# One block of edge groups per expert unit in a graph network's first stage

**Profiler page.** How to read it: one execution, slowest core, us unless ns; L and a number is a source line. 1 busy time by engine, 2 the same in 40 slices (tenths; PEclk the granted TensorE clock), 3 DMA queues, 4 the chain that set the end, 5 groups by cost and what they waited for, 6 DMA issues and landing times. The chain is left out here.

```text
span 6614.0 us, 87522 instructions
## 1 busy us (share of the span) xinstructions
PE 4241.7 (64%) x21671; PEld 3074.2 (46%) x21671; DVE 3630.0 (55%) x11687; ACT 1792.6 (27%) x5364; POOL 2907.1 (44%) x3028
## 2 busy tenths in 40 slices
PE   5354178888888888846655556664666666666660
PEld 4132155555555555524434344453555555555550
DVE  6674244544544445556666666674455555555557
ACT  0011022222222224423333333332333323333330
POOL 0255645555554100035555555503554554555550
PEclk9976588999999898866676776676777777777775
DMA  0203111111111000033233333302111111111115
GB/s 5 62 25 92 34 31 29 34 34 28 35 32 24 13 10 17 17 95 84 83 83 84 85 84 84 83 13 45 19 19 19 19 19 19 19 19 20 19 20 199
DMA packets 220265, 290.08 MB, mean 44 GB/s; under 512 B 75664, under 2 KB 173294, under 8 KB 219232
## 3 DMA queue, kind: packets, MB, share of 16 engines
q0 software_dynamic: 105648, 176.35, 11.8%
q1 hardware_dynamic: 114480, 112.07, 5.2%
HBM read 239.58 MB, written 48.63 MB: 44 GB/s over the span
## 5 line engine op out<-in xcount | busy, mean ns | idle before, releaser
L1047 POOL DMA_INDIRECT rtr_rows<-tabr,rtr_ix x1076 | 1017.3, 945 | 939.3 <-ACT rtr_ix L1061 630.3
L1688 POOL DMA_INDIRECT st_rows<-tab,graph_gsrc x880 | 865.6, 984 | 742.0 <-PE st_pe L1711 469.6
L1047 POOL DMA_INDIRECT gate_rows<-tab,gate_ix x884 | 837.8, 948 | 632.7 <-ACT gate_ix L1061 377.2
L1254 PE MATMUL gate_po<-gate_rows,gate_hot 128*128 128x264 f32 x1760 | 773.8, 587 | 123.5 <-DVE gate_rows L1166 78.0
L2503 PE MATMUL rtr_px<-all_XT,rtr_w 128*128 (+1 forms) x3136 | 578.4, 355 | 33.3 <-issue 32.0
L1201 DVE TENSOR_TENSOR gat_sum<-gat_sum,gate_po 128x264 f32 x880 | 375.7, 427 | 385.1 <-PE gate_po L1254 162.2
L2503 PEld LDWEIGHTS rtr_px<-all_XT,rtr_w 128*128 128x128 f32 x3136 | 552.7, 266 | 69.6 <-issue 62.4
L2514 PE MATMUL rtr_px<-rtr_w,rtr_hid 128*128 128x256 f32 x1568 | 491.7, 442 | 139.6 <-issue 138.3
L2028 DVE TENSOR_TENSOR st_acc<-st_acc,st_pe 128x65 f32 x880 | 195.8, 223 | 694.1 <-PE st_pe L1711 407.8
L1943 ACT ACTIVATE st_h<-st_ph,st_shift,st_scale 128x448 f32<-128x448 f32 x448 | 323.1, 723 | 888.7 <-PE st_ph L1799 794.3
L1254 PEld LDWEIGHTS gate_po<-gate_rows,gate_hot 128*128 128x128 f32 x1760 | 448.6, 282 | 227.2 <-issue 154.2
(11 more groups left out here) (409 smaller groups left out, 7508.5 us busy)
## 6 DMA issues: line engine op xcount, KB each, us to landing
ydram<-rtr_y SPq DMA_DIRECT2D x196, 128.0 KB
exp_ya<-ydram SPq DMA_DIRECT2D x7, 2688.0 KB
rtr_rows<-tabr,rtr_ix POOLq DMA_INDIRECT x1076
gate_rows<-tab,gate_ix POOLq DMA_INDIRECT x884
st_rows<-tab,graph_gsrc POOLq DMA_INDIRECT x880
tab<-kv_tabt SPq DMA_DIRECT2D x7, 924.0 KB, 4.2
gat_sum<-tab SPq DMA_DIRECT2D x1, 6468.0 KB
xtd<-kv_xt SPq DMA_DIRECT2D x49, 128.0 KB, 1.7
```

The lines of the kernel that those rows point to most:

```text
L1047: g.indirect_dma_start(rowsb[:, b, u, 0:ROW], None, table, bass.IndirectOffsetOnAxis(ix[:, b, u:u + 1], 0)).then_inc(s_rows[b], 16)
L1254: t.matmul(bank(b, u), one, w, start=True, stop=True).then_inc(s_sum, 1)
L1688: g.indirect_dma_start(self.rows[:, b, u, :], None, self.R.tab0, bass.IndirectOffsetOnAxis(self.R.gsrc[:, t:t + 1], 0)).then_inc(self.s_ro ...
```

**Timings so far.**

| | before |
|---|---|
| median of 3 runs | 6616.57 us |
| profiled execution, time | 6615.73 us |
| profiled execution, span | 6614.0 us |
| TensorE (PE) busy in the span | 4241.7 us, 64% |
| VectorE (DVE) busy | 3630.0 us, 55% |
| GpSimd (POOL) busy | 2907.1 us, 44% |
| PE busy, 1500 to 1700 us (inside Stage1) | 173.71 of 200 us, clock 0.95 |
| DVE busy, 1500 to 1700 us | 88.17 of 200 us |

**Reference program.**

```python
def _L0_gnn_ref(features, src, dst, W_gcn, b_gcn, W_out, b_out):
    ...
    x = features * norm_src @ W_gcn
    msg = x[src]
    agg = jax.ops.segment_sum(msg, dst, num_segments=n)
    h = agg * norm_dst + b_gcn
    h = jax.nn.relu(h)
    return h @ W_out + b_out

def _L0_ffn_ref(x, Wr, br, W1, b1, g1, be1, m1, v1, W2, b2, g2, be2, m2, v2, Wo, bo):
    ...
    h = jnp.einsum('bfd,edh->bfeh', x, W1) + b1
    h = jax.nn.relu(_bn(h, g1, be1, m1, v1))
    h = jnp.einsum('bfeh,ehk->bfek', h, W2) + b2
    h = jax.nn.relu(_bn(h, g2, be2, m2, v2))
    y = jnp.einsum('bfeh,ehd->bfed', h, Wo) + bo
    return jnp.einsum('bfed,fe->bfd', y, w)

x = x + _L0_gnn_ref(xn, ...) + _L0_mix_ref(xn[None], ...)[0]
x = x + _L0_ffn_ref(_layernorm(x, axis=-1)[None], ...)[0]
```

**Patch.** One block of edges per unit.

Function `share(u, k)` gave the k-th quarter of the groups of unit u; now it gives all of them for k = 2 and none for the other three. Share 2 is the one between the next expert's first layer and the output products; on VectorE it stands right before the piece of the sort. The number of groups done before a chunk's sums are collected is named in a new way and stays the same in substance: all groups of the units before.

```diff
     @classmethod
     def share(cls, u, k):
 
-        lo, hi = cls.groups(u)
-        return range(lo + (hi - lo) * k // 4, lo + (hi - lo) * (k + 1) // 4)
+        return range(*cls.groups(u)) if k == 2 else range(0)
 ...
                 if e == 6 and more:
-                    gather_sums(c + 1, self.share(unit, 0).stop)
+                    gather_sums(c + 1, self.groups(unit)[0])
```

**After the run.** Change in run time: +7.3%.

The kernel after takes 7109.24 us (median of 10 runs, 7084.89 to 7134.27) against 6617.18 us for the kernel before in the same comparison (10 runs): a ratio of 1.0735, 95% interval 1.0711 to 1.0759. Forecast were 6728 us.

A forecast was written before the change was run, and what follows sets the result against it. TensorE sets the pace, except where it waits for VectorE's first weighing with both output buffers full. Terms of 85, 26, minus 15 and 15 us gave +111 us: 6728 us, 8 times in 10 between 6675 and 6785.

The forecast's parts named there:

- Putting groups together saves TensorE no work: On TensorE: a lone group of edges costs 0.39 us from its start to the next, so grouping saves nothing.
- The first weighing comes 4.6 us later, so sorting units lose 3.4 us, 85 us in all: In 25 sorting units, additions ahead of the sort delay VectorE's weighing 4.6 us, less 1.2 us of TensorE's edge work.
- New waits may leave the products behind them slow: On TensorE: products following new waits may run slow (12 took 4.54 us); given no size in the sum.
- Experts 6 and 7 let TensorE through sooner: Strongest opposing case: sort pieces seldom end the wait and VectorE's queue is freer there; about 6590 us, no separate chance.

**Why the prediction was wrong.**

The direction was right, slower, but the size was not: forecast were 6728 us (6675 to 6785), measured 7109.24 us, 492 us above the kernel before where 111 us were forecast.

**The main cause, missed.** The four groups of edges of a unit now free their row buffers within 5 us, and GpSimd refills them in one unbroken run of 16 gathers, 20 us long. Deep in such a run TensorE's semaphore updates come out late, so the engines that wait for TensorE start late. Of the updates whose matmul ended from the 5th gather of a run on, 75% were over 1 us late (the median delay is 2.71 us); of the others, 4%. VectorE's and ScalarE's own updates were never over 0.02 us late. In the units these two engines sat idle for 592.1 us with nothing in the records that could have released them, 116.5 us before the change. Three runs on the chip show it from both sides. With the new order kept and 3 us of small memsets put behind every four gathers the kernel took 6786.31 us, 1.0228 times the kernel before in place of 1.0735, and no run was longer than four. With the new order kept and the refills tied to TensorE's progress through the unit it took 6825.51 us. With the old order kept and the refills bunched into runs of 16 it took 6908.32 us, 295 us above the kernel before, and TensorE never waited for the data of a gather there. So the runs of gathers cost some 320 us of the 492 (7109.24 less 6786.31, or 5.1 of the 7.4 points). What is left with the runs broken is about 150 us (6786.31 less 6632.62, the kernel before beside it): mostly the order of the edges, with some part of the pauses in it, which no run takes apart.

**The step that failed.** The prediction's sum went by what the block does to VectorE's queue before the first weighing, and by TensorE's turns. It followed VectorE's queue and TensorE's, and never asked what the block does to the third engine. GpSimd was not the bottleneck, its gathers had about 30 us per unit before (1377.19 us for 46 units) and need 20, and so no term stood for it: some 320 us were put at nothing. But the moment at which the block frees buffers sets when the gathers run and how densely.

**"Putting groups together saves TensorE no work": true, but it also costs.** The prediction priced the block at 0.39 us of TensorE per group. TensorE may be only two groups ahead of VectorE's additions, and an addition with its one-hot takes 1.72 us (start to start of two groups' additions in the kernel after, 1758.69 to 1760.41) against 0.56 us for the matmuls. So in a block of four TensorE waits twice, some 1.2 us each, in units with and without sort. With the runs broken that wait is 117.7 us over the units; before it did not occur.

**"The first weighing comes 4.6 us later, so sorting units lose 3.4 us, 85 us in all": counted in the wrong place.** TensorE's wait for the weighing hardly grew once the runs were broken, 139.0 us for 134.5 us. That TensorE now waits in the block instead, beside VectorE, is the likely reason; no run shows it. As a sum for the order, 111 us forecast against about 150 us measured, it was near, but by luck: the 85 us stood at a wait that grew by 4.5 us, and the waits that did grow had no term.

**"New waits may leave the products behind them slow": true, and left out of the sum.** The same matmuls of units 1 to 46 are busy 1161.15 us before, at a granted clock of 0.92, and 1237.77 us at 0.86 with the runs broken, 77 us more. In the kernel after they take 1304.64 us at 0.82.

**"Experts 6 and 7 let TensorE through sooner": true, but small.** The wait for normalised rows fell from 31.1 us to 1.9 us with the runs broken.

What stays open is why long runs of gathers hold TensorE's signals. It is not the bytes: with rows of 28 bytes instead of 392 the kernel took 7136.48 us (one run). It is not the place beside the output products alone, since the pauses left them there. The number of gathers or descriptors in a stretch is what is left; what they share with TensorE's signals was not found, nor with SyncE, whose seven loads took 15.79 us in such a run for 4.95 us before the change.

**What to carry to other kernels.**

When work is gathered into one block, list every buffer that the block frees and ask which engine will refill them all at once; a transfer engine with slack on average can still do harm in bursts. If a profile shows "remote" waits behind TensorE while GpSimd issues indirect DMAs without a gap, break the run: put a few microseconds of other work behind every four gathers, or tie the refills to progress elsewhere in the unit (both measured here). And a producer that may be only two buffers ahead loses time in any block longer than two, even if the busy times add up to the same.

**What the runs showed of the hardware that was not expected.**

With 16 gathers in most runs (one every 1.25 us) VectorE and ScalarE waited "remote" for 592.1 us over 46 units; with a pause of 3.5 us behind every four (1501.25 to 1504.79) for 49.2 us. In runs of four 8% of TensorE's updates were over 1 us late (30 of 382). With the gathers bunched and the old order kept, ScalarE followed TensorE at once at the third gather of a run and 2.1 us late at the eighth. The kernel before had some of it already: from the 5th gather of a run on, 55% of 60 updates were over 1 us late. What is held is the signal, at least where two output pairs were announced 0.14 us apart though the second took 1.99 us to compute. VectorE's and ScalarE's signals were on time within 0.02 us in every one of these kernels.

The Trainium skill, SBUF — State Buffer, "Who interferes with whom", says that DMA never contends with a compute engine and that TensorE and ScalarE never wait on anyone at their ports. The run with short rows agrees as far as bytes go. No run here shows TensorE waiting at a port; what comes late are its signals. But bunching the gathers alone cost 295 us and raised those "remote" waits from 116.5 to 458.5 us, so for the time of a kernel the measurement decides: indirect DMAs in close sequence are not free beside TensorE, wherever they meet it.
